# Three work items moved between engines in a slot-pipelined two-layer kernel

## The chip, the cores and the metric

The kernel runs on one core of a Trainium2 chip. The metric is the device time of one execution in microseconds (us). In the profile the engines are PE (TensorE, the matrix engine) with PEld (its weight loads), DVE (VectorE), ACT (ScalarE), POOL (GpSimd) and SP (SyncE, which issues transfers). "L843" is line 843 of the kernel before.

## What is computed

The input is 32 images of 128 channels and 32x32 pixels, in fp32. Two layers follow one another, and both add to a residual stream.

```python
# layer 0
x = x + rnn(_ln_c(x))              # batch norm, w_in, tanhshrink, w_ih, then a scan over all 1024 pixels:
                                   #   h = tanh(xg + h @ w_hh.T), 512 wide; out = h @ w_out.T + b_out
t = to_tokens(x)
t = t + moe(_ln_t(t))              # softmax over 8 experts, top 2, renormalised; expert_out = x @ W_e + b_e
x = from_tokens(t)
# layer 1
x = x + conv_scan(_ln_c(x))        # row by row: row = relu(conv1d_9(x_row + previous row) + bias)
t = to_tokens(x)
t = t + rnn2(_ln_t(t))             # batch norm over all tokens, then y = sigmoid(wx + y @ V.T) over 1024 tokens
x = from_tokens(t)
```

## The kernel before

All data of a stage stays in SBUF (the input is 16 MB, held as X). A first stage (until some 140 us) normalises the input. The last one (from some 3510 us) is the second recurrence. Between them lies the main loop, which this change is about.

**Slots.** The main loop handles groups of 4 pixels (`STEPS`) times 32 images, 128 tokens, in 256 groups. It is software-pipelined by slots: in slot `i`, stage `z` (input projection) works on group `i`, `rnn` on `i-1`, `moe` (output projection, router, experts) on `i-2`, `put` (sum of the experts, normalisation, write back) on `i-3`, `conv` on `i-11`, `ln` on `i-13` and `wx` on `i-14`. Two slots make one iteration of the hardware loop, since the convolution works on two groups at a time: in the odd slot (`s == 1`) GpSimd prepares the convolution's input and VectorE takes the statistics `WXS` of two groups; in the even slot the convolution ends. Each engine has its own program, in a fixed order, and they meet through semaphores alone. All stages are on from slot 14 to slot 255.

**The recurrence.** A slot has four steps. `step(t)` on PE multiplies the last state by `WHH` into the PSUM bank `bPRE[t % 2]` (L827, 16 products, 32 instructions) and then adds the input part of the next step into the other bank (L815). ScalarE takes `tanh` of the bank into `HTOK` (L478), and VectorE transposes it into the state `H` (L620), on which the next step of PE waits. The banks are accumulated into: after each `tanh` the bias `BG` is copied into the bank again (L608, `bias(t)`), on VectorE, behind the transposition.

**The gaps.** Between the steps PE does the other stages. In the first gap, between step 0 and step 1, it does in this order: `z` (L843, four instructions, into `bZ`), the experts' bias (L848, into `bT`), and the output projection `o` (L857, eight instructions, into `bM`). `z` waits for `WXS` of the slot before, since the statistics read the same bank.

**VectorE's slot.** Transposition and bias of step 0; `TC`, the output projection plus residual (L631); `INP`, the tanhshrink (L637, two instructions); transposition and bias of step 1; then the eight experts of the group: products `EPS` lie in two PSUM banks (experts 0 to 3 and 4 to 7), and each is scaled by its gate `GR[:, e]` and added into `ACC` (even experts) or `ACC2` (odd ones), L653 and L651. L671 adds the two. Statistics `ST3`, `MV3` of the `ln` stage are taken in between. Then follow `LTOK` (L674), `ST2`, `MV2` (L678, L680), step 2, `ST1`, `MV1`, `XLT` (L689), the router (`LG`, `MX`, `IX`), step 3, the gates (`GA`, `GB`, `GP`, `GQ`, `GR`, `GTX`, L709 to L722), and `WXS` (L726) in odd slots.

**GpSimd's slot.** The convolution's three operations (L402, L404, L406, odd slots), `gather` (L380, the next `XIN`), `TCH` and `TCL` (L413, L415, two parts of `TC` for the experts' products), then three pairs that turn a variance into a reciprocal deviation: `V3`, `R3` for `LTOK`, `V2`, `R2` for `XLT`, `V1`, `R1` for the router. Even slots end with `T3C` and a copy (L436, L438).

**ScalarE's slot.** `tanh` of step 0, the copy of the experts' bias into `ACC` (L483), two `tanh` for `z` (L488, `TH`), steps 1 and 2, the convolution's relu (L495), the router's `exp` (`EX`, L500), which waits for `MX`, step 3's `tanh` behind it, and three copies `X`, `CI`, `LC` (L504 to L516).

PE's waits in the rest of a slot: the first instruction of `moe` in the third gap (L905) waits for `LTOK`, and the experts' products (L878) wait for L671 (`comb_done`), since they write over the banks that the sum reads.

Of the kernel before, what the change touches and what calls it, by code (L numbers as in the profile page):

```python
# [46 lines left out]
def metaformer(nc, x, w_inT, b_in, w_ihT, b_ih, w_hhT, b_hh, w_outT, b_out, gamma0, beta0,  # L47
# [8 lines left out]
    with ctx:  # L56
# [3 lines left out]
        def sem(name):  # L60
# [9 lines left out]
        WIN = sb("WIN", [128, RIN])  # L70
# [39 lines left out]
        XLT = sb("XLT", [128, C])  # L110
        LTOK = sb("LTOK", [128, C])
        T3C = sb("T3C", [128, 2 * TOK])
# [29 lines left out]
        FWS, FWST = T3C[:, 0:C], ACC  # L142
        XS = CI[:, :, :, :].rearrange("p a b w -> p (a b w)").rearrange("p (u n) -> p u n", u=4)
# [30 lines left out]
                             "y2", "added", "stored"))  # L174
        zero_ready, banks_open, shift_ready = sem("zero_ready"), sem("banks_open"), sem("shift_ready")
# [147 lines left out]
        def _(pool):  # L323
# [65 lines left out]
            def slot(i, s, on, nxt):  # L389
# [21 lines left out]
                if "moe" in on:  # L411
                    wait_first(pool, tc_ready, o + 1, pool_waits)
                    nc.gpsimd.tensor_copy(TCH[:, :], TC[:, :]).then_inc(tch_ready, 1)  # L413
                    pool.wait_ge(tch_ready, o + 1)
                    nc.gpsimd.tensor_tensor(TCL[:, :], TC[:, :], TCH[:, :], ALU.subtract).then_inc(tcl_ready, 1)  # L415
                if "ln" in on:
                    wait_first(pool, mv3_ready, l + 1, pool_waits)
                    nc.gpsimd.tensor_scalar(V3[:, :], MV3[:, 1:2], EPS_T, None, ALU.add).then_inc(pv3, 1)
                    pool.wait_ge(pv3, l + 1)
                    nc.gpsimd.tensor_tensor(R3[:, :], V3[:, :], NHALF[:, 0:1], ALU.pow).then_inc(r3_ready, 1)  # L420
# [28 lines left out]
        def _(act):  # L449
# [20 lines left out]
            skewed(act, normed, evict, 3)  # L470

            def slot(i, s, on, nxt):
                g, o, n, q, l = i - 1, i - LAG["moe"], i - LAG["put"], i - LAG["conv"], i - LAG["ln"]

                def step(t):
                    if "rnn" in on:
                        act.wait_ge(pre_ready, STEPS * g + t + 1)
                        nc.scalar.activation(HTOK[:, :], bPRE[t % 2][:, 0:128], ACT.Tanh).then_inc(tanh_done, 1)  # L478
                step(0)
                if "put" in on:  # L480
                    act.wait_ge(acc_ps, n + 1)
# [55 lines left out]
        def _(dve):  # L537
# [65 lines left out]
            dve.wait_ge(bias_in, 1)  # L603
            dve.wait_ge(pre_open, 1)

            def bias(t):

                nc.vector.tensor_copy(bPRE[t % 2][:, 0:128], BG[:, :]).then_inc(bias_ready, 1)  # L608

            for t in range(2):  # L610
                bias(t)

            def slot(i, s, on, nxt):
                g, o, n, l, w = i - 1, i - LAG["moe"], i - LAG["put"], i - LAG["ln"], i - LAG["wx"]

                def state(t):

                    if "rnn" in on:
# [3 lines left out]
                        bias(t)  # L622

                state(0)
                if "moe" in on:
# [7 lines left out]
                        BOUT[:, 0:1], src.rearrange("p b s -> p s b"), ALU.add, ALU.add).then_inc(tc_ready, 1)  # L633
                if "z" in on:
# [6 lines left out]
                state(1)  # L641

                def experts(es):

                    for e in es:
                        src = EPS_BANKS[e // 4][:, (e % 4) * C:(e % 4 + 1) * C]
                        acc = (ACC, ACC2)[e % 2]
                        if e >= 2:
                            dve.wait_ge(comb, NE * n + e - 1)
                        if e == 1:  # L650
                            ins = nc.vector.tensor_scalar(ACC2[:, :], src, GR[:, 1:2], None, ALU.mult)  # L651
                        else:
                            ins = nc.vector.scalar_tensor_tensor(acc[:, :], src, GR[:, e:e + 1], acc[:, :], ALU.mult, ALU.add)  # L653
                        ins.then_inc(comb, 1)

                if "put" in on:
                    dve.wait_ge(acc_sb, n + 1)
                    dve.wait_ge(moe_ps, n + 1)
                    experts(range(0, 3))
# [3 lines left out]
                if "put" in on:  # L663
                    experts(range(3, 4))
                if "ln" in on:
                    wait_first(dve, st3, l + 1, dve_waits)
                    nc.vector.bn_aggr(MV3[:, :], ST3[:, :]).then_inc(mv3_ready, 1)
                if "put" in on:
                    experts(range(4, NE))
                    dve.wait_ge(comb, NE * n + NE)  # L670
                    nc.vector.tensor_tensor(ACC[:, :], ACC[:, :], ACC2[:, :], ALU.add).then_inc(comb_done, 1)  # L671
                if "ln" in on:
                    dve.wait_ge(r3_ready, l + 1)
                    nc.vector.tensor_scalar(LTOK[:, :], bT[:, 256:256 + C], MV3[:, 0:1], R3[:, 0:1],  # L674
                                            ALU.subtract, ALU.mult).then_inc(l_tok, 1)
                if "put" in on:
# [83 lines left out]
        def _(pe):  # L760
# [43 lines left out]
            def slot(i, s, on, nxt):  # L804
# [33 lines left out]
                if "z" in on:  # L838
                    pe.wait_ge(xin_ready, i + 1)
                    if "wx" in on:  # L840
                        pe.wait_ge(wxs, w >> 1)
                    for k in range(KI):
                        last = mm(bZ[:, k * TOK:(k + 1) * TOK], WINS[:, k * 128:(k + 1) * 128], XIN[:, s, :],  # L843
                                  start=True, stop=True)
                    last.then_inc(z_ps, 1)
                if "put" in on:
                    pe.wait_ge(gt_sb, n + 1)
                    mm(bT[:, 0:C], GTX[:, :], EB4[:, :], start=False, stop=True, skip_group_check=True).then_inc(acc_ps, 1)  # L848
                if "moe" in on:
# [9 lines left out]
                    last.then_inc(o_ps, 1)  # L859
                step(1)  # L860
# [39 lines left out]
                if "moe" in on:  # L900
# [124 lines left out]
```

## Time and profile before

| | |
|---|---|
| median of 3 runs | 4270.56 us (4266.59 to 4275.50) |
| the profiled execution | 4266.21 us |
| its span | 4264.5 us |
| mean granted clock of PE | 0.987 |
| busy: PE, PEld, DVE, ACT, POOL | 94%, 75%, 62%, 27%, 32% |
| the main loop with all stages on | some 340 to 3416 us |

A row of the timeline gives the start in us from the span's start, the duration, the engine, the line, the operation with its tiles and shapes, the number of instructions merged, and in brackets the idle time of the engine before it with what ended it. Ends of matmuls are modelled, and consecutive ones overlap: one group of matmuls starts before the record of the group ahead of it ends. Where times of a slot are given relative to its start, the start is that of its first L827.

### The profile page before, as it was taken

What the parts mean: (1) busy time and instruction counts of PE and PEld (TensorE: products, weight loads), DVE (VectorE), ACT (ScalarE), POOL (GpSimd) and SP (SyncE); (2) the same over time, 40 slices, a digit from 0 to 9 for tenths busy, and PEclk for the clock granted to TensorE, in tenths of its full rate; (3) what the DMA queues carried; (4) which work ended last, traced back from release to release, by engine and by line L of the source; (5) the groups of instructions that cost most, each with busy time, mean ns of one, the idle gap of its engine ahead of it and who ended that gap; (6) DMA issues with size and microseconds to landing.
All of it is one profiled execution on the core that took longest, in us unless ns stands there. A gap on an engine that the chain in (4) does not pass through costs nothing.

```text
span 4264.5 us, 177778 instructions
## 1 busy us (share of the span) xinstructions
PE 3994.5 (94%) x64922; PEld 3204.4 (75%) x64922; DVE 2623.6 (62%) x11735; ACT 1146.0 (27%) x4290; POOL 1362.9 (32%) x3105
## 2 busy tenths in 40 slices
PE   5789999999999999999999999999999979999998
PEld 4578888888787888878878888788888865666665
DVE  7677777777777777777777777777777741111111
ACT  7422222222222222222222222222222212222222
POOL 5323333333333333333333333333333330000000
PEclk8899999999999999999999999999999988999999
DMA  4100000000000000000000000000000000211111
GB/s 153 47 7 11 10 10 10 10 10 10 10 10 10 10 10 10 10 10 10 10 10 10 10 10 10 10 14 10 10 10 10 5 20 21 64 39 44 44 44 49
DMA packets 218878, 87.90 MB, mean 21 GB/s; under 512 B 139952, under 2 KB 205904, under 8 KB 218704
## 3 DMA queue, kind: packets, MB, share of 16 engines
q1 hardware_dynamic: 215168, 83.91, 7.6%
q10 hardware_dynamic: 3664, 3.37, 0.2%
q8 instruction: 29, 0.48, 0.0%
q14 instruction: 17, 0.14, 0.0%
HBM read 53.70 MB, written 33.55 MB: 20 GB/s over the span
## 4 chain that ended last, share of the span: by engine, by line
PE 46%; DVE 32%; issue 12%; POOL 5%; DVEq 4%; ACT 0%; ACTq 0%; POOLq 0%
DVE ACC L653 9%; PE bank L966 7%; PE bank L953 7%; PE bank L827 7%; PE bank L857 5%; PE bank L878 4%; PE bank L843 4%; PE bank L949 4%; PE bank L815 3%; DVE INP L637 2%; DVE bank L608 2%; DVE LTOK L674 2%; POOL R L430 2%; DVE H L620 2%; DVE ACC L671 2%
## 5 line engine op out<-in xcount | busy, mean ns | idle before, releaser
L827 PE MATMUL bank<-WHH,H 128*32 128x128 f32 x32768 | 1107.7, 276 | 10.3 <-DVE H L620 10.3
L827 PEld LDWEIGHTS bank<-WHH,H 128*32 128x32 f32 x32768 | 832.7, 109 | 219.9 <-issue 93.0
L815 PE MATMUL bank<-WIH,INP 128*32 128x128 f32 x16384 | 635.7, 273 | 1.4 <-DVE INP L637 1.4
L478 ACT ACTIVATE HTOK<-bank 128x128 f32<-128x128 f32 x1024 | 278.7, 272 | 1035.5 <-PE bank L827 1034.7
L653 DVE SCALAR_TENSOR_TENSOR ACC<-bank,GR,ACC 128x128 f32<-128x128 f32 x1792 | 542.8, 340 | 0.6 <-ACT ACC L483 0.6
L966 PEld LDWEIGHTS bank<-Y,VT 128*128 128x128 f32 x2048 | 310.7, 189 | 251.1 <-ACT Y L528 251.1
L815 PEld LDWEIGHTS bank<-WIH,INP 128*32 128x32 f32 x16384 | 468.9, 110 | 1.8 <-DVE INP L637 1.7
L953 PE MATMUL bank<-INP 128*128 128x384 bf16 (+1 forms) x1546 | 456.1, 351 | 0.5 <-DVE ACC L739 0.5
L743 DVE TENSOR_SCALAR bank<-INP,SH 128x512 f32<-128x512 f32 x66 | 49.7, 754 | 617.2 <-ACT Y L528 616.0
L966 PE MATMUL bank<-Y,VT 128*128 128x32 f32 x2048 | 411.3, 283 | 0.9 <-ACT Y L528 0.9
L631 DVE SCALAR_TENSOR_TENSOR TC<-bank,BOUT,XR 128x128 f32<-128x128 f32 x256 | 116.0, 453 | 479.5 <-PE bank L857 479.5
L885 PE MATMUL bank<-CCL,CWH 128*128 128x256 f32 x1152 | 366.6, 318 | 1.6 <-POOL CCL L406 1.6
L885 PE MATMUL bank<-CCH,CWH 128*128 128x256 f32 x1152 | 360.6, 313 | 7.9 <-POOL CCH L404 7.9
L413 POOL CAST TCH<-TC 128x128 fp32r<-128x128 f32 x256 | 75.1, 293 | 852.2 <-DVE TC L631 849.6
L528 ACT ACTIVATE Y<-bank 128x32 f32<-128x32 f32 x1024 | 201.8, 197 | 516.5 <-PE bank L966 516.5
L885 PE MATMUL bank<-CCH,CWL 128*128 128x256 f32 x1152 | 340.2, 295 | 0.0
L620 DVE STREAM_TRANSPOSE H<-HTOK 128x128 f32<-128x128 f32 x1024 | 315.7, 308 | 23.5 <-ACT HTOK L478 12.4
L500 ACT ACTIVATE EX<-MX 128x1 f32<-128x1 f32 x256 | 75.5, 295 | 796.0 <-DVE MX L696 796.0
L843 PE MATMUL bank<-XIN,WINS 128*128 128x128 f32 x1024 | 182.5, 301 | 109.0 <-DVE WXS L726 109.0
L608 DVE COPY bank<-BG 128x128 f32<-128x128 f32 x1026 | 274.2, 267 | 1.5 <-PE bank L801 1.4
L857 PE MATMUL bank<-H,WOUT 128*128 128x128 f32 x2048 | 270.5, 275 | 0.0
L885 PEld LDWEIGHTS bank<-CCL,CWH 128*128 128x128 f32 x1152 | 222.8, 193 | 51.5 <-issue 48.8
(143 smaller groups left out, 7403.9 us busy)
## 6 DMA issues: line engine op xcount, KB each, us to landing
CI<-in_x SPq DMA_DIRECT2D x64, 256.0 KB, 2.8
XR<-in_x SPq DMA_DIRECT2D x32, 512.0 KB, 5.3
lt_rows<-LC SPq DMA_DIRECT2D x256, 64.0 KB, 1.6
XR<-lt_rows SPq DMA_DIRECT2D x32, 512.0 KB, 3.2
out<-X SPq DMA_DIRECT2D x8, 2048.0 KB, 8.7
WHH<-in_w_hhT ACTq DMA_DIRECT2D x1, 1024.0 KB
X<-in_conv_w ACTq DMA_DIRECT2D x1, 576.0 KB
WIH<-in_w_ihT ACTq DMA_DIRECT2D x1, 512.0 KB
```

The source lines that it names most:

```text
L478: nc.scalar.activation(HTOK[:, :], bPRE[t % 2][:, 0:128], ACT.Tanh).then_inc(tanh_done, 1)
L528: nc.scalar.activation(YS[:, w, :], bank[w // 16][:, (w % 16) * B:(w % 16 + 1) * B], ACT.Sigmoid).then_inc(y2, 1)
L608: nc.vector.tensor_copy(bPRE[t % 2][:, 0:128], BG[:, :]).then_inc(bias_ready, 1)
L620: nc.vector.transpose(H[:, 1 - s, :, t, :], HTOK[:, :].rearrange("p (k i) -> p k i", k=KH)).then_inc(h_sb, 1)
L653: ins = nc.vector.scalar_tensor_tensor(acc[:, :], src, GR[:, e:e + 1], acc[:, :], ALU.mult, ALU.add)
L815: mm(pre[B * j:B * j + B, 0:128].rearrange("p (k i) -> p k i", k=KH), INP[:, par, k, t * B:(t + 1) * B], of_group(WIH[:, k, :], j), start= ...
L827: last = mm(bPRE[t % 2][B * j:B * j + B, 0:128].rearrange("p (k i) -> p k i", k=KH), H[:, ph, k, pt, :], of_group(WHH[:, k, :], j), start= ...
L843: last = mm(bZ[:, k * TOK:(k + 1) * TOK], WINS[:, k * 128:(k + 1) * 128], XIN[:, s, :], start=True, stop=True)
L857: last = mm(bM[:, 0:TOK], WOUT[:, k, :], H[:, s, k, :, :].rearrange("p s b -> p (s b)"), start=(k == 0), stop=(k == KH - 1))
L885: last = mm(bC[:, 0:2 * TOK].rearrange("p (b w) -> p b w", w=WW), w4[:, at * C:(at + 1) * C], tok[:, :, at:at + WW], start=(k == 0), stop= ...
L953: return mm(to[:, 0:cols], ZERO[:, 0:128], ZERO[:, 0:cols], start=True, stop=True)
L966: mm(bank[w // 16][:, (w % 16) * B:(w % 16 + 1) * B], VT[:, :], YS[:, (w - 1) % WW, :], start=False, stop=True, skip_group_check=True).the ...
```

## The change

Four things change.

1. **The first gap on PE** is now `o` (L857), experts' bias (L848), `z` (L843).
2. **The bias copies** (L608) move from VectorE to ScalarE, right behind each `tanh`.
3. **Four of the eight experts** (4 to 7) are scaled by ScalarE into a new SBUF tile `PROD` (four activations with the gate as scale, ahead of the copy into `ACC`), and summed by GpSimd in two additions, behind `TCL` and ahead of `V3`. VectorE adds the result in as it takes expert 1.
4. **VectorE's order**: experts 0 and 2 now stand ahead of step 1's transposition and `INP` behind it; experts 1 and 3 follow `MV3`; `LTOK` stands ahead of the sum of `ACC` and `ACC2`.

`XLT` shares its buffer with `ACC2`, and `WIN` with `T3C`, to make room for `PROD`.

```diff
-        XLT = sb("XLT", [128, C])
+        XLT = ACC2
+        PROD = sb("PROD", [128, NE // 2, C])
+        WIN = T3C
@@ gpsimd, slot, behind TCL, ahead of V3 @@
+                if "put" in on:
+                    wait_first(pool, prod, n + 1, pool_waits)
+                    nc.gpsimd.tensor_tensor(PROD[:, 0:2, :], PROD[:, 0:2, :], PROD[:, 2:4, :], ALU.add
+                                            ).then_inc(prod_sum, 1)
+                    pool.wait_ge(prod_sum, n + 1)
+                    nc.gpsimd.tensor_tensor(PROD[:, 0, :], PROD[:, 0, :], PROD[:, 1, :], ALU.add
+                                            ).then_inc(prod_ready, 1)
@@ scalar, slot @@
                         nc.scalar.activation(HTOK[:, :], bPRE[t % 2][:, 0:128], ACT.Tanh).then_inc(tanh_done, 1)
+                        act.wait_ge(tanh_done, STEPS * g + t + 1)
+                        bias(t)
                 step(0)
                 if "put" in on:
+                    act.wait_ge(moe_ps, n + 1)
+                    act.wait_ge(gr_ready, n + 1)
+                    act.wait_ge(comb_done, n)
+                    for e in range(NE // 2, NE):
+                        last = nc.scalar.activation(PROD[:, e - NE // 2, :],
+                                                    EPS_BANKS[1][:, (e - NE // 2) * C:(e - NE // 2 + 1) * C],
+                                                    ACT.Copy, scale=GR[:, e:e + 1])
+                    last.then_inc(prod, 1)
                     act.wait_ge(acc_ps, n + 1)
@@ vector, slot @@
                                             ).then_inc(h_sb, 1)
-                        bias(t)
+                def experts(es):
+                    half = NE // 2
+                    for e in es:
+                        src = EPS_BANKS[0][:, e * C:(e + 1) * C]
+                        acc = (ACC, ACC2)[e % 2]
+                        more = acc[:, :]
+                        if e == 1:
+                            dve.wait_ge(prod_ready, n + 1)
+                            more = PROD[:, 0, :]
+                        elif e >= 2:
+                            dve.wait_ge(comb, half * n + {2: 1, 3: 3}[e])
+                        nc.vector.scalar_tensor_tensor(acc[:, :], src, GR[:, e:e + 1], more, ALU.mult, ALU.add
+                                                       ).then_inc(comb, 1)
+                if "put" in on:
+                    dve.wait_ge(acc_sb, n + 1)
+                    dve.wait_ge(moe_ps, n + 1)
+                    experts((0, 2))
+                state(1)
                 if "z" in on:
                     ...
-                state(1)
-                if "put" in on:
-                    experts(range(0, 3))
                 if "ln" in on:
                     nc.vector.bn_stats(ST3[:, :], bT[:, 256:256 + C]).then_inc(st3, 1)
-                if "put" in on:
-                    experts(range(3, 4))
                     nc.vector.bn_aggr(MV3[:, :], ST3[:, :]).then_inc(mv3_ready, 1)
                 if "put" in on:
-                    experts(range(4, NE))
-                    nc.vector.tensor_tensor(ACC[:, :], ACC[:, :], ACC2[:, :], ALU.add).then_inc(comb_done, 1)
+                    experts((1, 3))
                 (LTOK)
+                if "put" in on:
+                    dve.wait_ge(comb, NE // 2 * n + NE // 2)
+                    nc.vector.tensor_tensor(ACC[:, :], ACC[:, :], ACC2[:, :], ALU.add).then_inc(comb_done, 1)
@@ tensor, slot, between step(0) and step(1) @@
-                (z) (experts' bias) (o)
+                (o) (experts' bias) (z)
@@ tensor, slot, ahead of the experts' products @@
                         pe.wait_ge(comb_done, n + 1)
+                        pe.wait_ge(prod, n + 1)
```

## Rows read from the trace of the kernel before

**Rows 1.** Costliest groups: VectorE's bias copies, busy us, mean ns, idle before.

```profile
L608 DVE COPY bank<-BG 128x128 f32<-128x128 f32 x1026 | 274.2, 267 | 1.5 <-PE bank L801 1.4
```

**Rows 2.** Windows: length; PE, PEld, DVE, ACT, POOL busy (instructions); PE's clock; DMA.

```profile
340.00:3416.00 3076.00, 2941.64 (x55676) 2470.89 (x55675) 2205.84 (x10134) 762.54 (x2743) 1187.55 (x2740) 1.00 0.05 10
```

**Rows 3.** Waits of PE in the whole span: total us, times, longest.

```profile
PE bank L843 <- DVE WXS L726: 109.0, 120, 1.1
...
PE bank L905 <- DVE LTOK L674: 27.4, 121, 1.7
```

**Rows 4.** Timeline, PE, an odd and an even slot: start, us, operation, idle.

```profile
2007.58 1.08 PE L827 MATMUL bank<-WHH,H 128*32 128x128 f32 x32
...
2009.02 0.71 PE L843 MATMUL bank<-XIN,WINS 128*128 128x128 f32 x4
...
2009.80 1.06 PE L857 MATMUL bank<-H,WOUT 128*128 128x128 f32 x8
...
2019.76 0.27 PE L931 MATMUL bank<-IDRW,XLT 128*128 128x128 f32 x1
...
2019.98 1.08 PE L827 MATMUL bank<-WHH,H 128*32 128x128 f32 x32
...
2022.40 0.71 PE L843 MATMUL bank<-XIN,WINS 128*128 128x128 f32 x4 [0.90 <-DVE WXS L726]
...
2033.37 1.08 PE L827 MATMUL bank<-WHH,H 128*32 128x128 f32 x32
```

**Rows 5.** Timeline, DVE, the odd slot.

```profile
2011.53 0.45 DVE L631 SCALAR_TENSOR_TENSOR TC<-bank,BOUT,XR 128x128 f32<-128x128 f32 x1 [1.83 <-PE bank L857]
...
2014.13 1.12 DVE L653 SCALAR_TENSOR_TENSOR ACC<-bank,GR,ACC 128x128 f32<-128x128 f32 x4
...
2015.29 0.29 DVE L671 TENSOR_TENSOR ACC<-ACC 128x128 f32<-128x128 f32 x1
...
2015.50 0.40 DVE L674 TENSOR_SCALAR LTOK<-bank,MV,R 128x128 f32<-128x128 f32 x1
...
2016.25 0.18 DVE L680 BATCH_NORM_AGGREGATE MV<-ST 128x2 f32<-128x6 f32 x1 [0.15 <-DVE ST L678]
...
2019.61 0.31 DVE L620 STREAM_TRANSPOSE H<-HTOK 128x128 f32<-128x128 f32 x1
...
2021.91 0.43 DVE L726 BATCH_NORM_STATS2 WXS<-bank 128x256 f32 x1 [0.24 <-issue]
```

**Rows 6.** Timeline, POOL, the odd slot.

```profile
2009.55 0.73 POOL L402 TENSOR_TENSOR CI<-CI,Y  x1 [2.02 <-ACT CI L506]
...
2011.04 0.73 POOL L406 TENSOR_TENSOR CCL<-CI,CCH 128x256 fp32r<-128x256 f32 x1 [0.19 <-POOL CCH L404]
...
2011.72 0.41 POOL L380 COPY XIN<-X 128x128 f32 x1
...
2012.52 0.46 POOL L415 TENSOR_TENSOR TCL<-TC,TCH 128x128 fp32r<-128x128 f32 x1
...
2014.40 0.22 POOL L418 TENSOR_SCALAR V<-MV 128x1 f32<-128x1 f32 x1 [1.42 <-DVE MV L667]
...
2017.89 0.57 POOL L430 TENSOR_TENSOR R<-V,NHALF 128x1 f32<-128x1 f32 x1
```

**Rows 7.** Timeline, ACT, the odd slot.

```profile
2008.72 0.28 ACT L478 ACTIVATE HTOK<-bank 128x128 f32<-128x128 f32 x1
...
2010.16 0.63 ACT L488 ACTIVATE TH<-bank,ZB 128x128 f32<-128x128 f32 x2
...
2019.27 0.26 ACT L478 ACTIVATE HTOK<-bank 128x128 f32<-128x128 f32 x1
```

**Rows 8.** Timeline, POOL and DVE, at the first convolution.

```profile
280.55 0.73 POOL L402 TENSOR_TENSOR CI<-CI,Y 128x256 f32<-128x256 f32 x1 [1.79 <-ACT CI L506]
280.58 0.73 DVE L709 TENSOR_SCALAR GA<-IOTA,IXF,G 128x8 f32<-128x8 f32 x1
```

**Rows 9.** Timeline, PE, a slot before the convolution starts.

```profile
264.43 0.50 PE L878 MATMUL bank<-EWH,TCH 128*128 128x512 f32 x1 [0.62 <-DVE ACC L671]
```

More of the change, by code:

```diff
@@ L69, in metaformer @@
         WIH = sb("WIH", [128, KI, RH])
-        WIN = sb("WIN", [128, RIN])
         WINS = sb("WINS", [128, RIN])
@@ L174, in metaformer @@
                              "y2", "added", "stored"))
+        prod, prod_sum, prod_ready = sem("prod"), sem("prod_sum"), sem("prod_ready")
         zero_ready, banks_open, shift_ready = sem("zero_ready"), sem("banks_open"), sem("shift_ready")
@@ L470, in _, with bias @@
             skewed(act, normed, evict, 3)
+            act.wait_ge(bias_in, 1)
+            act.wait_ge(pre_open, 1)
+            def bias(t):
+                nc.scalar.copy(bPRE[t % 2][:, 0:128], BG[:, :]).then_inc(bias_ready, 1)
+            for t in range(2):
+                bias(t)
             def slot(i, s, on, nxt):
@@ L478, in step @@
                         nc.scalar.activation(HTOK[:, :], bPRE[t % 2][:, 0:128], ACT.Tanh).then_inc(tanh_done, 1)
+                        act.wait_ge(tanh_done, STEPS * g + t + 1)
+                        bias(t)
                 step(0)
                 if "put" in on:
+                    act.wait_ge(moe_ps, n + 1)
[6 more added lines that the diff above has]
+                    last.then_inc(prod, 1)
                     act.wait_ge(acc_ps, n + 1)
@@ L602, in _ @@
             dve.wait_ge(quad_ready, 1)
[L603 to L610, printed above, removed]
-                bias(t)
             def slot(i, s, on, nxt):
@@ L621, in state @@
                                             ).then_inc(h_sb, 1)
-                        bias(t)
                 state(0)
@@ L640, in slot @@
                     last.then_inc(inp_ready, 1)
-                state(1)
[L643 to L654, printed above, removed]
-                if "put" in on:
-                    dve.wait_ge(acc_sb, n + 1)
-                    dve.wait_ge(moe_ps, n + 1)
-                    experts(range(0, 3))
                 if "ln" in on:
@@ L662, in slot @@
                     nc.vector.bn_stats(ST3[:, :], bT[:, 256:256 + C]).then_inc(st3, 1)
-                if "put" in on:
-                    experts(range(3, 4))
-                if "ln" in on:
                     wait_first(dve, st3, l + 1, dve_waits)
@@ L668, in slot @@
                 if "put" in on:
-                    experts(range(4, NE))
-                    dve.wait_ge(comb, NE * n + NE)
-                    nc.vector.tensor_tensor(ACC[:, :], ACC[:, :], ACC2[:, :], ALU.add).then_inc(comb_done, 1)
+                    experts((1, 3))
                 if "ln" in on:
@@ L837, in slot @@
                 step(0)
[L838 to L848, printed above, removed]
                 if "moe" in on:
@@ L859, in slot @@
                     last.then_inc(o_ps, 1)
+                if "put" in on:
+                    pe.wait_ge(gt_sb, n + 1)
+                    mm(bT[:, 0:C], GTX[:, :], EB4[:, :], start=False, stop=True, skip_group_check=True).then_inc(acc_ps, 1)
+                if "z" in on:
+                    pe.wait_ge(xin_ready, i + 1)
+                    if "wx" in on:
+                        pe.wait_ge(wxs, w >> 1)
+                    for k in range(KI):
+                        last = mm(bZ[:, k * TOK:(k + 1) * TOK], WINS[:, k * 128:(k + 1) * 128], XIN[:, s, :],
+                                  start=True, stop=True)
+                    last.then_inc(z_ps, 1)
                 step(1)
```

## The prediction

> **What bounds the kernel now.** I read the span first, then the windows over the main loop, the waits of PE, and the timeline of two neighbouring slots. The profiled execution took 4266.2 us, 1.7 more than its span. The main loop with all stages on fills 3076 us of it, PE is busy for 2942 us of these at full clock, and VectorE for 2206 [rows 2]. So at most 4% is to be had there, and all the rest of PE's work stays. Of PE's waits two belong to this loop: `z` (L843) for the statistics `WXS`, 109.0 us in 120 cases, and L905 for `LTOK`, 27.4 us in 121 [rows 3]. In the timeline an odd slot starts at 2007.58, the even one at 2019.98, the next odd one at 2033.37 [rows 4]: 12.40 and 13.39 us, a pair 25.79. In the odd slot `z` starts 1.44 us after the slot does; in the even one 2.42 us, so the wait costs 0.98. There is a third, hidden one: L931 starts 0.22 us ahead of the next slot's first L827 [rows 4], about half of which (an estimate; bounds 0 and 0.22) is its own time. The rest is a wait for the state of step 3, whose transposition starts at 2019.61 and ends at 2019.92 [rows 5], 0.06 ahead of L827.
>
> PE's floor for a pair is then 25.79 - 0.98 - 0.23 (27.4 / 121) - 2 x 0.11 = 24.36 us: 12.29 in the odd slot, 12.07 in the even.
>
> What holds the transposition is a chain through three engines: the eight experts, L671, `MV2` (2016.25), GpSimd's two pairs until `R1` ends at 2018.46 [rows 6], the router, `EX` on ScalarE, and step 3's `tanh` behind it at 2019.27 [rows 7]. The same chain goes on through the gates to `WXS`, which ends at 2022.34, 0.06 ahead of `z` [rows 4, 5]. PE is nearly full and this chain is nearly as long as a slot, so a gain needs both.
>
> **The change, part by part.** Times below are from the slot's first L827.
>
> *First gap.* PE's work is the same, its order is new. `z` now comes 1.2 us later (behind `o`, 0.98, and L848, 0.23; L843 to L857 is 0.78 for `z` and L848 together, so `z` alone is 0.55, and L857 to the next step 0.98, an estimate from this slot's sequence): at 2.65 rather than 1.44. `WXS` ended 2.36 after the start of the even slot, so its wait goes, all 0.98 of it, even with nothing else changed. `o` starts 0.78 earlier; `TC` on VectorE follows from 3.95 to 3.17 and ends at 3.62 [rows 4, 5]. `o` waits for the copies `CI` and `LC` on ScalarE; the convolution's L402 follows `CI` and starts at 1.97, so `CI` was done well ahead. I take no wait, 0.1 as its upper bound.
>
> *Bias copies.* Four leave VectorE for ScalarE. Of their 0.27 us each [rows 1] some 0.2 is the engine's (consecutive operations overlap), and only the ones between the transposition of step 1 and `MV3`, and between that of step 3 and the gates, lie on the chain. ScalarE is 25% busy [rows 2]. The nearest row is its own `tanh` of the same shape between the same memories in reverse, 0.28 [rows 7]; bounds 0.2 and 0.5. The bank is needed one step later, so it is covered: the copy ends some 0.6 after the `tanh` starts, and L815 into that bank starts over 2 us after. If step 0's is late it pushes the activations below.
>
> *Four activations.* Step 0's `tanh` starts at 1.14 [rows 7]; bias copy from 1.5 to 1.75. The activations need `GR`, computed ahead of `WXS`, which starts 1.93 after the even slot does [rows 4, 5]; I take 1.5 (an estimate), and 1.9 as the latest. Two `TH` take 0.63, so 0.37 for the first and 0.26 for each more [rows 7]: 1.15 for four, from 1.85 to 3.0. Queued behind them are the copy into `ACC`, `TH` (`z` ends at 3.36, so 3.43 to 4.06), and the `tanh` of step 1, not due before 4.35. So 0.3 of room; at 0.37 each (no overlap) the room is just gone. Nothing on the path.
>
> *GpSimd's additions.* One of 128x256 and one of 128x128. The nearest rows are L402, 0.73, and L415, 0.46 [rows 6]; with two gaps of 0.08 (an estimate; L406's is 0.19, the upper bound) 1.35 in all, or 1.57. In the odd slot the convolution's three operations end at 4.19 and `gather` at 4.55; the cast and `TCL` ended 0.85 after `gather`, at 5.40 [rows 6]. Additions then until 6.75, and `V3` at 6.83. Before, `V3` started at 6.82 [rows 6], held by `MV3`: so the free time of 1.4 us ahead of it is just used up.
>
> The Trainium skill speaks against this step: "GPSIMD Engine Reference", Engine selection, gives GpSimd about twice VectorE's time for element-wise work with two inputs. Here L415 (0.46) against L671 (0.29) is 1.6 times. At twice, by an estimate from the page, the two additions would take some 0.3 longer, and the pair below 24.9 instead of 24.6.
>
> *VectorE.* Between step 1's transposition and `MV3` stood the bias copy, four experts at 0.26 ((1.12 - 0.33) / 3, [rows 5]); now `INP`, 0.52. Experts 0 and 2 fit between `TC` and the transposition. So `MV3` is 0.18 + 1.04 - 0.52 = 0.7 earlier, less about 0.1 for its dependence on `ST3`, and could let `V3` start at 6.2.
>
> **Odd slot.** `V3` 6.83 (GpSimd's queue), `R3` ends at 7.70 (0.22 + 0.08 + 0.57), `LTOK` 7.74, the sum of `ACC` and `ACC2` 0.32 later (0.40 less the 0.08 by which L671 and L674 overlap), 8.06. Expert 3 is done at 7.5. `MV2` starts 0.75 after the last operation ahead of `ST2` (2015.50 to 2016.25): 8.81, against 8.67 now. The rest of the chain is unchanged and 0.14 later: the slot takes 12.54.
>
> **Even slot.** No convolution ahead: `TCL` starts 0.54 after `TC` ends [rows 5, 6], 4.16 to 4.62, additions until 5.97, `V3` 6.2 with `MV3`, `LTOK` 7.11, sum 7.43, `MV2` 8.18, 0.49 earlier than now. The state of step 3 is ready at 12.34 - 0.49 = 11.85, below PE's floor of 12.07, which decides. L905 follows `LTOK` (7.5) at 8.2: its wait goes too.
>
> **Sum.** A pair 12.54 + 12.07 = 24.61, down 1.18; times 120 pairs [rows 3] is 141 us. Slots before the convolution (about ten) are bound by VectorE; there the products wait 0.62 us for the sum [rows 9], which comes 0.3 earlier: 3 us. 4266.2 - 144 = 4122 for the profiled execution. The median of the runs is 0.1% above it; so 4127, which I round to 4128. Start, end and second recurrence are untouched.
>
> **Rivals.**
>
> *A. PE's floor in both slots (15%).* For it: odd slots miss the floor by only 0.25 in my sum. Against: the GpSimd queue has no room. 1.43 x 120 + 3 = 175, some 4096.
>
> *B. GpSimd's chain is longer than its rows (20%).* The two engines get in each other's way. At the first convolution VectorE's L709 took 0.73 while L402 ran beside it from 280.55 [rows 8]; its usual duration is 0.28. One such collision on the chain in each odd slot costs about 0.5 x 120 = 60: 4188. Against: in the steady slots `TCL` ran from 2012.52 beside VectorE's work with no such stretch, and the additions meet `INP` and `ST3`, which read PSUM.
>
> The Trainium skill's "SBUF — State Buffer", "SBUF: two separate sides", has the rule: the two share a pair of ports, held by one instruction at a time, when VectorE's has two SBUF inputs or a two-port mode. By it, the trace's row is explained, and the sum L671 would be the one to be hit; it stands after `R3`, when GpSimd waits.
>
> *C. The wait only moves (5%).* `o` now stands first and waits for ScalarE, or L905 and L878 wait for a later `LTOK` and sum, about 1.1 in the odd slot. Then the time stays at 4271. Against: the chain's parts above, of which none is that large.
>
> *D. Slower (6%).* GpSimd becomes the bound of every slot: its queue holds the three reciprocals on which `LTOK`, `XLT` and the router wait. From additions 1.2 us longer per odd slot (2.5 instead of 1.35), or 0.6 over the room in both, the gain is gone; at 2 us the time is 4270 + 0.8 x 120 = 4366. For it only rows 8.
>
> **How the numbers follow.** My own case has 54%, with 4110 to 4160 as its range (a tenth of a us per slot either way, and the bounds of ScalarE's prices). The range, 4092 to 4195, reaches down to A and up to B; the bounds of the gaps (0.22 x 120 = 26) and of the wait at `o` (0.1 x 240 = 24) lie inside. A measurement here tells 0.2% (9 us) from no change. Faster: 54 + 15 + 20 and small parts, 0.90; same 0.03; slower 0.07.
>
> **What the profile after would show.** PE's wait for `WXS` gone from the list. Odd slots longer than even ones (12.5 and 12.1), where even ones are longer now. In odd slots `V3` right behind the second addition with no idle time; four activations of about 0.37, the last ended by 3.1; `TC` at 3.2. L905 without wait. The prediction fails if the additions exceed 0.73 and 0.46, if ScalarE's `tanh` of step 1 starts later than 0.07 after its bank, if VectorE's small operations stretch beside GpSimd, or if PE waits at `o`.

## The result and the profile after

The changed kernel takes 4068.57 us (median of 4 runs, 4064.26 to 4071.27); the kernel before, run beside it, 4269.86. The ratio is 0.9526 [0.951, 0.9543]: 201 us faster, where 142 were forecast, and below the low end of the stated range. The profiled execution took 4069.05 us, its span is 4067.0.

The waits of PE after, in the order of [rows 3]: total us, times, longest.

```profile
PE bank L788 <- ACT XR L471: 51.2, 47, 9.5
PE bank L903 <- POOL CCH L406: 8.0, 4, 2.0
PE bank L845 <- DVE H L639: 7.7, 21, 0.5
```

Both waits of [rows 3] have left the list. What heads it now belongs to the first stage; the main loop has none above 8.0 us. The window over the main loop with all stages on answers to [rows 2]:

```profile
331.00:3137.00 2806.00, 2805.88 (x54167) 2390.00 (x54167) 1862.80 (x8001) 1265.51 (x4524) 1414.38 (x3131) 1.00 0.05 11
```

PE is busy for 2805.88 of 2806.00 us, at the full granted clock. The record shows no time in which PE waits; that none is hidden in it either is tested in the third experiment below. The parts 4 and 5 of the page say the same (chain that ended last; costliest groups):

```profile
PE 92%; DVE 3%; issue 2%; POOL 2%; ACT 0%; ACTq 0%; DVEq 0%; POOLq 0%
...
L485 ACT COPY bank<-BG 128x128 f32<-128x128 f32 x1026 | 276.3, 269 | 45.7 <-PE bank L819 13.2
L505 ACT ACTIVATE PROD<-bank,GR 128x128 f32<-128x128 f32 x1024 | 292.2, 368 | 3.4 <-issue 2.9
```

In the timeline of PE an even slot starts at 2003.46, the odd one behind it at 2015.38 and the next at 2027.66: 11.92 and 12.28 us, a pair 24.20, where it was 25.79 in [rows 4]. (By the starts of the experts' bias in all slots it was 25.80.) Their rows, the counterparts of [rows 4]:

```profile
2003.46 0.75 PE L845 MATMUL bank<-WHH,H 128*32 128x128 f32 x20
...
2006.12 0.61 PE L875 MATMUL bank<-XIN,WINS 128*128 128x128 f32 x4
...
2009.68 1.08 PE L845 MATMUL bank<-WHH,H 128*32 128x128 f32 x32
...
2011.47 0.40 PE L923 MATMUL bank<-IDRW,TC 128*128 128x136 f32 x2
2011.61 0.48 PE L896 MATMUL bank<-EWH,TCH 128*128 128x512 f32 x1
...
2015.17 0.27 PE L950 MATMUL bank<-IDRW,ACC 128*128 128x128 f32 x1
2015.38 1.08 PE L845 MATMUL bank<-WHH,H 128*32 128x128 f32 x32
...
2018.04 0.61 PE L875 MATMUL bank<-XIN,WINS 128*128 128x128 f32 x4
...
2027.66 0.41 PE L845 MATMUL bank<-WHH,H 128*32 128x128 f32 x6
```

`z` (L875) starts 2.66 us after either slot's start, so the even slot no longer waits for `WXS`. The other engines in the odd slot, first GpSimd's timeline (the counterparts of [rows 6], with `V3` of the even slot ahead of them):

```profile
2009.67 0.22 POOL L427 TENSOR_SCALAR V<-MV 128x1 f32<-128x1 f32 x1 [0.23 <-DVE MV L684]
...
2017.36 0.73 POOL L404 TENSOR_TENSOR CI<-CI,Y  x1 [2.11 <-ACT CI L534]
...
2019.53 0.41 POOL L382 COPY XIN<-X 128x128 f32 x1
2019.89 0.29 POOL L415 CAST TCH<-TC 128x128 fp32r<-128x128 f32 x1
2020.26 0.47 POOL L417 TENSOR_TENSOR TCL<-TC,TCH 128x128 fp32r<-128x128 f32 x1
2020.68 0.74 POOL L420 TENSOR_TENSOR PROD<-PROD 128x256 f32<-128x256 f32 x1
2021.50 0.46 POOL L423 TENSOR_TENSOR PROD<-PROD 128x128 f32<-128x128 f32 x1
2021.92 0.22 POOL L427 TENSOR_SCALAR V<-MV 128x1 f32<-128x1 f32 x1
```

then VectorE's (those of [rows 5]):

```profile
2018.66 0.45 DVE L649 SCALAR_TENSOR_TENSOR TC<-bank,BOUT,XR 128x128 f32<-128x128 f32 x1 [1.52 <-PE bank L864]
...
2023.16 0.28 DVE L693 TENSOR_TENSOR ACC<-ACC 128x128 f32<-128x128 f32 x1
...
2023.92 0.18 DVE L698 BATCH_NORM_AGGREGATE MV<-ST 128x2 f32<-128x6 f32 x1 [0.15 <-DVE ST L696]
...
2027.22 0.31 DVE L639 STREAM_TRANSPOSE H<-HTOK 128x128 f32<-128x128 f32 x1
```

and ScalarE's (those of [rows 7]):

```profile
2016.83 0.27 ACT L485 COPY bank<-BG 128x128 f32<-128x128 f32 x1
2017.04 1.14 ACT L505 ACTIVATE PROD<-bank,GR 128x128 f32<-128x128 f32 x4
...
2018.69 0.63 ACT L516 ACTIVATE TH<-bank,ZB 128x128 f32<-128x128 f32 x2 [0.18 <-PE bank L875]
2019.73 0.28 ACT L496 ACTIVATE HTOK<-bank 128x128 f32<-128x128 f32 x1 [0.41 <-PE bank L845]
```

GpSimd runs from L404 into `V3` (L427) without a pause, as forecast, but `V3` starts 6.54 after the slot, not 6.83. VectorE's `MV2` (L698) is at 8.54 and step 3's state is ready 12.15 after the start (2027.53), 0.13 ahead of the next slot's first matmul. ScalarE does all four activations in 1.14 and has a pause of 0.41 ahead of step 1's `tanh`.

Between the first and the last of the 256 slots (start to start of the experts' bias) lay 3276.9 us before and 3073.3 after: -203.6. Of it 120 x 1.60 = 192 are the pairs, some 6 the eight slots ahead of the convolution (11.93 to 11.2 each), the rest the slots in which stages come on and go off. From the last one to the span's end it was 800.5 and is 806.0: +5.5. In all -198, with a span 197.5 shorter (these are two profiled executions; the medians are 201 apart).

### The profile page after: what moved, and what is told of

It is laid out like the page before. It is cut to its first block, busy times and chain, and to the rows that moved or that the text cites. A ratio compares the mean times of both kernels' runs of the same rounds, so it can differ in the third digit from the quotient of the medians.

```text
span 4067.0 us, 177941 instructions
## 1 busy us (share of the span) xinstructions
PE 3938.4 (97%) x64922; PEld 3194.1 (79%) x64922; DVE 2308.0 (57%) x9685; ACT 1724.3 (42%) x6340; POOL 1649.3 (41%) x3617
## 4 chain that ended last, share of the span: by engine, by line
PE 92%; DVE 3%; issue 2%; POOL 2%; ACT 0%; ACTq 0%; DVEq 0%; POOLq 0%
PE bank L845 25%; PE bank L903 12%; PE bank L833 11%; PE bank L896 8%; PE bank L972 7%; PE bank L985 7%; PE bank L864 7%; PE bank L968 4%; PE bank L875 3%; PE bank L939 3%; PE bank L884 2%; PE bank L923 1%; PE bank L869 1%; DVE STX L577 1%; PE bank L946 1%
## 5 line engine op out<-in xcount | busy, mean ns | idle before, releaser
L864 PE MATMUL bank<-H,WOUT 128*128 128x128 f32 x2048 | 296.5, 288 | 0.9 <-ACT LC L544 0.9
L485 ACT COPY bank<-BG 128x128 f32<-128x128 f32 x1026 | 276.3, 269 | 45.7 <-PE bank L819 13.2
L505 ACT ACTIVATE PROD<-bank,GR 128x128 f32<-128x128 f32 x1024 | 292.2, 368 | 3.4 <-issue 2.9
L864 PEld LDWEIGHTS bank<-H,WOUT 128*128 128x128 f32 x2048 | 247.8, 191 | 51.7 <-issue 27.2
L665 DVE SCALAR_TENSOR_TENSOR ACC<-bank,GR,ACC 128x128 f32<-128x128 f32 x768 | 268.5, 350 | 20.9 <-ACT ACC L511 2.2
```

The costliest lines, as they stand in the source:

```text
L485: nc.scalar.copy(bPRE[t % 2][:, 0:128], BG[:, :]).then_inc(bias_ready, 1)
L505: last = nc.scalar.activation(PROD[:, e - NE // 2, :], EPS_BANKS[1][:, (e - NE // 2) * C:(e - NE // 2 + 1) * C], ACT.Copy, scale=GR[:, e:e ...
L864: last = mm(bM[:, 0:TOK], WOUT[:, k, :], H[:, s, k, :, :].rearrange("p s b -> p (s b)"), start=(k == 0), stop=(k == KH - 1))
```

## The experiments

Each kernel ran beside the kernel before; its ratio is to that. "Pair" is an odd and an even slot by the starts of the experts' bias, as measured over the steady slots. Line numbers shift by a few from kernel to kernel. The diffs are shortened: names in parentheses and lines such as `step 3: tanh` stand for the blocks of code that they name.

**1. The parts, alone and in pairs.** Six kernels complete a table of the three parts: gap order (G), bias copies on ScalarE (B), and experts with VectorE's new order (E). E bundles points 3 and 4 of the change, which were not tested apart.

`e1_gap_only`, the kernel before with

```diff
-                (z) (experts' bias) (o)
+                (o) (experts' bias) (z)
```

> The kernel before with part 1 alone: the first gap on PE in the new order (o, experts' bias, z); bias copies and all eight experts stay on VectorE. My theory: the wait of z for WXS (0.98 us in each even slot) is the largest piece and goes by the order alone; TC comes 0.78 us earlier, so expert sums end some 0.2 us earlier and most of L905's wait goes as well; a pair of slots takes some 24.6 us instead of 25.79, 120 x 1.2 = 144 us less: about 4126 us, ratio 0.966. Rival 1 (VectorE is the bound): the chain of step 3's state is as long as before, the wait moves from z to the first step of the slot, and the time falls by less than 40 us (above 4230). Rival 2 (all three parts are needed): about half, 4190.

Measured 4117.08 us, 0.9643 [0.9627, 0.9659]; slots 12.28 and 12.25, a pair 24.53. As expected: the order of three items alone gives three quarters of what all parts give together. Its PE rows at the third gap of an even slot, and the `LTOK` ahead of L905 (timeline):

```profile
2014.83 1.08 PE L827 MATMUL bank<-WHH,H 128*32 128x128 f32 x32
...
2016.36 0.41 DVE L674 TENSOR_SCALAR LTOK<-bank,MV,R 128x128 f32<-128x128 f32 x1
2016.82 0.50 PE L905 MATMUL bank<-IDRW,TC 128*128 128x136 f32 x2
2017.07 0.48 PE L878 MATMUL bank<-EWH,TCH 128*128 128x512 f32 x1
...
2018.41 0.43 PE L827 MATMUL bank<-WHH,H 128*32 128x128 f32 x8
```

L905 has no idle time noted here (its record has 0.04, too little to be printed), and yet step 2 to step 3 takes 3.58 us, where the changed kernel takes 2012.95 - 2009.68 = 3.27. It is a wait all the same: `LTOK` ends at 2016.77, 0.05 ahead of L905, and so it does in every steady even slot of this kernel, where it ends 0.48 ahead in the changed one.

`e2_bias_only`, the kernel before with

```diff
@@ scalar, behind each tanh (the first two copies, ahead of the loop, move too) @@
+                        act.wait_ge(tanh_done, STEPS * g + t + 1)
+                        nc.scalar.copy(bPRE[t % 2][:, 0:128], BG[:, :]).then_inc(bias_ready, 1)
@@ vector, behind each transposition @@
-                        bias(t)
```

> The kernel before with part 2 alone: the four bias copies per slot on ScalarE. My theory: VectorE's chain is some 0.4 us shorter per slot, z still waits for WXS but 0.4 us less; a pair takes about 25.3 us, 4210 us in all, ratio 0.986. Rival (bias copies never lay on the path): within 0.3% of before, 4270. Rival (ScalarE's copy is slow or late): slower than 4275.

Measured 4175.21 us, 0.9783 [0.9767, 0.9799]; 12.21 and 12.80, a pair 25.01. More than expected. Its waits of PE:

```profile
PE bank L844 <- DVE WXS L727: 52.8, 120, 0.5
```

The wait for `WXS` fell from 109.0 to 52.8, by 0.47 per even slot. That fits two copies of some 0.2 each in the chain to `WXS`; which ones was not tested.

`e3_experts_only`, the changed kernel with the old gap and the bias on VectorE:

```diff
-                (o) (experts' bias) (z)
+                (z) (experts' bias) (o)
@@ vector, behind each transposition; the copy behind ScalarE's tanh goes @@
+                        bias(t)
```

> The kernel after with parts 1 and 2 undone: only four experts on ScalarE and GpSimd and VectorE's new order; PE's old first gap, bias copies on VectorE. My theory: z, experts' bias, o in the old order keep TC late, GpSimd's additions follow TC and TCL, so the expert sum comes no earlier than before: 25.8 us per pair in steady slots, 4260 to 4272 us, ratio 0.998 to 1.000. Rival (the title's part is what gains: VectorE relieved by 1.1 us per slot): 4150 or less.

Measured 4263.04 us, 0.9986 [0.9976, 0.9995]; 12.43 and 13.30, a pair 25.73. As expected: alone it is worth almost nothing. Its waits of PE:

```profile
PE bank L860 <- DVE WXS L743: 96.4, 120, 0.9
...
PE bank L844 <- DVE H L637: 43.0, 142, 1.0
```

What is saved at `WXS`, and at L905, comes back as a wait for the state `H` of step 3 (the table below has the sizes).

`e4_gap_and_bias`: both edits of the first two, on the kernel before.

> The kernel before with parts 1 and 2, all eight experts on VectorE. My theory: a pair takes about 24.4 us against 24.20 of the kernel after, so 4090 to 4100 us, ratio 0.959: the experts' move brings only the last 20 to 30 us. Rival (the experts' move carries at least a third of the gain): 4135 or more.

Measured 4089.67 us, 0.9582 [0.9566, 0.9598]; 12.28 and 12.05, a pair 24.33. As expected.

`e5_no_gap_order`: the changed kernel with the old gap.

```diff
-                (o) (experts' bias) (z)
+                (z) (experts' bias) (o)
```

> The kernel after with part 1 undone (first gap again z, experts' bias, o). My theory: TC is 0.78 us later and z waits for WXS again; a pair takes 25.3 to 25.5 us against 24.20, so 4200 to 4225 us. The bias copies alone gave 25.01 us per pair; by my theory this kernel is worse than that one, since the experts' detour over ScalarE and GpSimd sits behind the late TC. Rival (parts add up independently: experts' part 0.05, bias 0.79): 24.95 us, about 4160.

Measured 4196.89 us, 0.9827 [0.981, 0.9843]; 12.25 and 12.95, a pair 25.20: just under what was expected, and slower than the bias copies alone. Its waits of PE:

```profile
PE bank L861 <- DVE WXS L744: 71.0, 120, 0.7
PE bank L845 <- DVE H L639: 29.4, 136, 0.6
```

`e6_no_bias`: the changed kernel with the bias copies back on VectorE.

```diff
@@ vector, behind each transposition; the copy behind ScalarE's tanh goes @@
+                        bias(t)
```

> The kernel after with part 2 undone (bias copies on VectorE behind the transpositions). My theory: odd slots stay at 12.28 us or rise to 12.35, even ones rise from 11.92 to some 12.2, since step 3's state comes 0.3 us later; 4100 us. Rival (new order and experts' move suffice, even slots stay at 11.92): 4070.

Measured 4097.72 us, 0.9595 [0.9579, 0.9611]; 12.29 and 12.13, a pair 24.42. As expected.

The last three columns say where each kernel loses time against the changed one. They are differences of the distances between the starts of PE's steps, with the same instructions between them, per pair of slots (medians over 110 steady pairs): step 0 to step 1 (`z` and its wait for `WXS`), step 2 to step 3 (L905 and its wait for `LTOK`), and step 3 to the next slot's step 0 (the wait for the state `H`).

| parts | us | pair | at `z` | at L905 | at the state |
|---|---|---|---|---|---|
| none | 4269.86 | 25.80 | 0.98 | 0.60 | 0.02 |
| G | 4117.08 | 24.53 | 0 | 0.31 | 0.02 |
| B | 4175.21 | 25.01 | 0.51 | 0.29 | 0 |
| E | 4263.04 | 25.73 | 0.87 | 0.18 | 0.48 |
| G, B | 4089.67 | 24.33 | 0 | 0.13 | 0 |
| G, E | 4097.72 | 24.42 | 0 | 0 | 0.21 |
| B, E | 4196.89 | 25.20 | 0.66 | 0.09 | 0.24 |
| all | 4068.57 | 24.20 | 0 | 0 | 0 |

The gains of the parts don't add: 1.27 + 0.79 + 0.07 = 2.13 a pair, where all three give 1.60. G alone removes the whole wait of `z` and leaves 0.31 at L905. B takes that down to 0.13, and E takes away the rest: this is all of E's gain beside G and B. Beside B alone E costs 0.19: 0.20 less at L905, but 0.15 more at `z` and 0.24 at the state.

**2. How much room GpSimd has.** `e7_pool_extra`, the changed kernel with one addition more on GpSimd, into an own tile that nobody reads:

```diff
                                             ).then_inc(prod_ready, 1)
+                    nc.gpsimd.tensor_tensor(PADX[:, :], TCH[:, :].bitcast(F32), TCH[:, :].bitcast(F32), ALU.add)
```

> The kernel after with one more GpSimd addition of 128x128 (0.46 us) ahead of V3 in every slot; it adds TCH to itself into a tile that nothing reads. It measures the room in GpSimd's queue. My theory: in odd slots the room is 0.05 to 0.15 us, they become 12.28 + 0.3 to 0.4; in even slots V3 waits 0.23 us for MV3 anyway, they become 11.92 + 0.1 to 0.2; in all +50 to +70 us, 4125 us. Rival (PE alone sets both slots, the chain has 0.5 us of room): unchanged, 4070. Rival (the chain has no room at all): +0.46 and +0.23 per pair, +83 us, 4152.

Measured 4101.78 us, 0.9604 [0.9588, 0.962]; 12.55 (+0.27) and 11.93 (+0.01). From its timeline of GpSimd and its waits of PE:

```profile
2016.75 0.46 POOL L424 TENSOR_TENSOR PROD<-PROD 128x128 f32<-128x128 f32 x1
2017.17 0.40 POOL L426 TENSOR_TENSOR PADX<-TCH 128x128 f32<-128x128 f32 x1
2017.53 0.22 POOL L429 TENSOR_SCALAR V<-MV 128x1 f32<-128x1 f32 x1
```

```profile
PE bank L847 <- DVE H L641: 30.3, 141, 0.5
```

The addition took 0.40 and put `V3` 0.36 later than it would stand (0.78 after the start of L424, 0.42 without it). The odd slot grew by 0.27 of it, the even one by 0.01. So in the changed kernel GpSimd's chain has some 0.1 us of room in odd slots: it is not what sets the slot, but it is next. In even slots `V3` waited 0.23 us for `MV3` (the row at 2009.67 above), so most of the addition went into that pause. The cost was smaller than expected (33 us more than the changed kernel, where 50 to 70 were expected): the even slots had more room than I gave them, and the addition took 0.40, not 0.46.

**3. Is there a hidden wait at the slot's end?** `e8_step3_early`, the changed kernel with step 3's `tanh` ahead of `EX`, and its transposition ahead of the index search:

```diff
@@ scalar @@
+                step 3: tanh
                     act.wait_ge(mx_ready, o + 1)
                     nc.scalar.activation(EX[:, :], MX[:, 0:1], ACT.Exp, scale=-1.0, bias=MX[:, 1:2]).then_inc(e_ready, 1)
-                step(3)
+                bias(3)
@@ vector @@
                 (MX)
+                state(3)
                 (IX, IXF, DN)
-                state(3)
```

> The kernel after with step 3's tanh ahead of the router's exp on ScalarE and step 3's transposition ahead of MAX_INDEX on VectorE, so that the state of step 3 is ready some 0.4 us earlier in each slot. Theory A (PE's own work is the floor in both slots, 12.28 and 11.92, and the 0.21 us between the last transpose and step 0 is its own): both slots unchanged within 0.02 us, the slots before the convolution 0.2 to 0.4 us shorter, 4064 to 4069 us. Theory B (the state still holds step 0, since it comes 0.13 us ahead of it): 0.05 to 0.1 us shorter per slot, 4045 to 4055 us.

Measured 4066.49 us, 0.9524 [0.9508, 0.954]; the steady slots 12.28 and 11.92, unchanged, as theory A has it; the slots ahead of the convolution 10.59, 0.6 shorter, where at most 0.4 was expected. From its timeline, the end of an odd slot:

```profile
2009.59 0.31 DVE L644 STREAM_TRANSPOSE H<-HTOK 128x128 f32<-128x128 f32 x1
...
2010.36 0.27 PE L956 MATMUL bank<-IDRW,ACC 128*128 128x128 f32 x1
...
2010.56 0.42 PE L851 MATMUL bank<-WHH,H 128*32 128x128 f32 x8
```

The state is ready at 2009.90, 0.66 ahead of the step that needs it, and the distance from the slot's last matmul to that step is still 0.20. So the 0.22 of [rows 4] is PE's own, and 12.28 and 11.92 are PE's floor, for this order of its work.

**4. Was the chain the limit before?** `e9_ltok_first`, the kernel before with `LTOK` (L674) ahead of the sum (L671):

```diff
+                (LTOK)
                 if "put" in on:
                     dve.wait_ge(comb, NE * n + NE)
                     nc.vector.tensor_tensor(ACC[:, :], ACC[:, :], ACC2[:, :], ALU.add).then_inc(comb_done, 1)
-                (LTOK)
```

> The kernel before with one swap on VectorE: LTOK ahead of the sum of ACC and ACC2. LTOK comes some 0.18 us earlier (R3 is ready at 2015.28, LTOK started at 2015.50), the sum and all that follows it 0.11 us later. Theory A (slots of before are held by the chain through the sum, MV2, the reciprocals, the router, step 3's state and WXS, and PE's wait at L905 is paid out of the same time): 0.1 us longer per slot, +10 to +30 us, 4280 to 4300. Theory B (each of PE's waits counts by itself, as my prediction and the tally of the result add them): L905's wait and its exposed weight load shrink by 0.1 to 0.2 us per slot, 25 to 40 us less, 4230 to 4245.

Measured 4309.14 us, 1.0094 [1.0078, 1.0109]; 12.55 and 13.52, a pair 26.07. Its waits of PE:

```profile
PE bank L844 <- DVE WXS L727: 108.7, 120, 1.1
PE bank L828 <- DVE H L620: 64.8, 264, 0.8
```

L905's wait has gone from the list, but not from the kernel: step 2 to step 3 of the even slot takes 3.57 us, 0.18 less than before, and 3.28 in the odd one, 0.11 less. Both slots are longer by 0.13 and 0.14 even so, since the wait for the state grew by 0.33 and 0.25. The lengthening is about what the swap adds from the start of the last four experts to `ST2` (2022.16 - 2020.33 = 1.83, where the kernel before has 1.69). So in the kernel before the chain through the sum held both slots with no room: what was taken off PE's wait at L905 alone gave nothing, and the chain's length passed through one for one. The direction was right; the size came out above what was expected, some 7 us of it behind the loop (807.7 against 800.5), where the granted clock was lower (see the fifth experiment).

**5. The second recurrence.** `e10_step3_warm`: as `e8_step3_early`, with 14 matmuls on PE behind the last slot, into a free bank.

```diff
+            for _ in range(14):
+                mm(EPS_BANKS[1][:, :], TCH[:, :], EWH[:, 0:512], start=True, stop=True)
```

> The kernel of e8 (step 3's tanh and transposition earlier) with 14 matmuls of 512 columns, from real tiles into a bank that nothing reads any more, between the main loop and the wait for the second layer's weights, where PE idles 5.7 us. If the low granted clock at the start of the second recurrence (0.58 over 20 us in the kernel after) comes from this idle time, the stretch from the last slot to the end falls from 802 to 808 us to under 800, and the time to 4055 to 4062 us. Otherwise the time is that of e8, 4066 us.

Measured 4062.98 us, 0.9511 [0.9498, 0.9524]. The first 20 us from the recurrence's first product on, in the kernel before, in the changed one, in `e8_step3_early` and in this one, one fence each:

```profile
3533.50:3553.50 20.00, 19.12 (x108) 12.88 (x107) 1.71 (x2) 6.01 (x25) 0.00 (x0) 0.81 0.08 27
```

```profile
3331.40:3351.40 20.00, 19.12 (x82) 15.26 (x82) 1.70 (x2) 4.84 (x19) 0.00 (x0) 0.50 0.03 9
```

```profile
3325.90:3345.90 20.00, 19.12 (x108) 12.89 (x108) 1.70 (x2) 6.01 (x25) 0.00 (x0) 0.81 0.08 27
```

```profile
3327.00:3347.00 20.00, 18.90 (x81) 15.26 (x82) 1.70 (x2) 4.84 (x19) 0.00 (x0) 0.50 0.04 9
```

The granted clock is the column before the last two. Over this stretch it was 0.81 before and in `e8_step3_early`, where PE did 108 matmuls, and 0.50 in the changed kernel and in this one, the lower of its two levels (1.2 GHz) throughout, with 82 and 81 matmuls. From the first product to the span's end it took 731.0 and 731.8 us in the first pair, 735.6 and 734.9 in the second. The added matmuls cured nothing: the stretch from the last slot to the end is 805.4 us, not under 800, and 801.6 in `e8_step3_early`, which differs by them alone. In the 20 us ahead of the first product PE was busy for 12.9 us in this kernel, and for 8.0 to 8.5 in the other three. Over all kernels the time from the last slot to the end lies between 800 and 809 us. What decides it stays open: there is one profiled execution of each kernel, so it can differ from run to run as well as from kernel to kernel. The kernel's ratio overlaps with those of `e8_step3_early` and of the change, so it is the best median of this study and no proven gain over the changed kernel.

## Why the prediction was wrong

The gain per pair was 1.60 us instead of 1.18. The two large waits were seen and went away, but two terms of the sum were mis-sized: PE's floor, above all the price of L905's wait (0.23 a pair, measured 0.60), and GpSimd's queue, which was taken for the limit of the odd slot (12.54) and is not (12.28, PE's own). The steps, one by one.

**The wait of `z`: right.** 0.98 per pair is gone, with `z` at 2.66 (forecast 2.65).

**L905's wait: the term was mis-sized.** I priced it as 27.4 / 121 = 0.23, the idle time that PE's record shows. It was worth 0.60 per pair: 0.49 in the even slot and 0.11 in the odd one (medians; the table above). Start to start the stretch from step 2 to step 3 of an even slot was 2030.93 - 2027.18 = 3.75 us before and is 3.27 now, with the same instructions: 0.48 in this slot. Start to start is what counts, for two reasons that the rows show (of the kernel before, the rest of that stretch is L885's last matmul at 2028.85, L905 at 2029.34 and L878 at 2029.59). The record of the matmul ahead of the wait reaches into the next one's time (their ends are modelled), which hides some 0.16 of the pause: L885's last matmul started at 2028.85, and with no wait the group follows 0.12 behind it (2023.62 to 2023.74 in the changed kernel), so 0.37 was lost where 0.21 is noted. And the weights: in the changed kernel L923's load starts 0.12 ahead of its first matmul, while before both start at 2029.34, and from there to the first product L878 it took 0.25 instead of 0.14. The rows of PEld, before and after:

```profile
2029.34 0.30 PEld L905 LDWEIGHTS bank<-IDRW,TC 128*128 128x128 f32 x2 [0.41 <-DVE LTOK L674]
```

```profile
2023.62 0.31 PEld L923 LDWEIGHTS bank<-IDRW,TC 128*128 128x128 f32 x2
```

The second part held in odd slots too (3.39 before, 3.28 now), where no wait was on the list at all; there too `LTOK` ended only 0.05 ahead of L905, and its load and its matmul started together.

The Trainium skill's "TensorE: Matmul & The Clock Gate", "Architectural detail: the array is 16× 32×32, not 1× 128×128", says that PE's queue can pull a weight load ahead of matmuls in flight. The trace agrees with it: the load is 0.12 ahead where the group does not wait, and not ahead where it does.

**The third, hidden wait: 0.01, not 0.11.** I took 0.11 off each slot for it. The distance, 0.22 before, is 0.21 after and 0.20 in `e8_step3_early`, where the state is early. Together: a floor of 12.42 - 0.14 = 12.28 (0.11 of it at L905) and 13.38 - 0.98 - 0.48 = 11.92, where I had 12.29 and 12.07. Two errors of opposite sign made the odd slot's floor look right, which was luck; the even slot's was 0.15 too high.

**GpSimd's queue decides the odd slot: wrong, by 0.26.** This is the step that carried most of the miss, 0.26 of 0.41 per pair. The durations were right (0.73 and 0.46 forecast; 0.74 and 0.46), the distances were not. `TCL` to the first addition is 0.42 us, start to start, and the second addition to `V3` is 0.42 too: less than the 0.47 and 0.46 of the first one's own record, where I had added a gap of 0.08 each time. That makes 0.12 twice, and the cast and `TCL` were done 0.05 sooner. Only between the two additions, where the second waits for the first, did the gap hold (0.82 for 0.74). `V3` came 0.29 earlier than forecast, `MV2` 0.27, and the chain is done at 12.15: under PE's 12.28, which decides. `e7_pool_extra` shows that the forecast was near the edge all the same: some 0.1 more and GpSimd would have set the slot.

**Even slot: PE's floor decides.** Right in kind: `V3` starts at 6.21, where 6.2 was forecast, and has 0.23 idle ahead of it. For the size see the floor above.

**ScalarE: right.** Four activations in 1.14 (forecast 1.15), bias copies 0.27, no wait at `o`, none at step 1's `tanh`.

**Collisions (rival B): none in the steady slots.** Between 450 and 3000 us no operation of VectorE in the changed kernel is over 0.12 us longer than the median of its line. Of the sum, which I had named as the one to be hit, L693 shows 0.28 us, against 0.29 in [rows 5]. GpSimd's addition of the same shape took 0.46, 1.6 times that. The Trainium skill's "GPSIMD Engine Reference", "4.1 Engine selection", gives about twice. At this size the trace does not agree with it. One collision was made by an edit: in `e8_step3_early` VectorE's cast `IXF` took 0.41 us instead of 0.17 in 77 of 227 steady slots, each time starting 0.01 to 0.02 us after GpSimd's copy `X<-T3C`, and the slots were no longer for it:

```profile
2010.04 0.40 POOL L447 COPY X<-T3C 128x256 f32 x1 [0.18 <-POOL T3C L445]
2010.06 0.41 DVE L726 CAST IXF<-IX 128x8 f32<-128x8 uint32 x1
```

**Rival A is what happened**, and I gave it 15%. Its time was mis-sized by the same floor: 4096 with a pair of 24.36, against 24.20. The 0.16 x 120 = 19 us account for most of the 27 between it and the result. So with GpSimd's chain right the forecast would have been 4096, inside my range; that the result lies below the range is due to the floor, and the largest error in the floor is the price of L905's wait.

**Early slots and tail.** The slots ahead of the convolution are shorter by 0.7 each, not 0.3, which is 3 us more than forecast: I had counted only the experts there, and alone they brought nothing (11.98 to 12.35, where the kernel before has 11.93); the slots went to 11.64 with the bias copies alone, to 11.76 with the gap's order alone, to 11.46 with both and to 11.2 with the experts on top. The 5.5 us behind the loop were not foreseen and go the other way; 4.6 of them lie in the second recurrence, whose first 20 us ran at a granted clock of 0.50 and not 0.81. Sum: -192 - 6 - 5 + 5.5 = -198, where the 5 is what is left of the loop's 203.6, in the slots in which stages come on and go off.

**What the edits are worth** was not asked in the prediction in that form, but my sum took the chain and PE as two separate limits. The table bears that out. Before, both stood at the same place: `e9_ltok_first` shows the chain with no room, `e1_gap_only` reaches PE's floor in odd slots (12.28) by order alone. Why E is a loss beside B without G: `WXS` and the state come later by more than L905 gains. Through which instruction they come later was not taken apart.

## What to carry to other kernels

Price a wait of PE by the distance between the starts of two steps with the same instructions, with the wait and without, and not by the idle time of its row: here 0.48 against 0.23, and 0.11 where the row showed none. Compare such distances over all kernels of a study: they say where each edit gains and where it loses. When an engine is nearly full and a chain is as long as the slot, the gains of single edits neither add nor tell the sign of an edit in company, so work out each side's floor first and take the larger; the same edit (E) cost 0.19 a pair in one company and gained 0.13 in another. Count the room of a queue in pitches of that queue (start to start of neighbours), not in durations plus a guessed gap.

## What was not expected of the hardware

- PE's row can hide a wait: in `e1_gap_only` L905 has no idle time noted, and the stretch is 3.58 instead of 3.27 us. With G and B together (`e4_gap_and_bias`) the record has no idle time at all, and the stretch is still 0.13 longer: the weight load starts with the group instead of 0.11 ahead of it.
- Operations on GpSimd that don't depend on one another start before the record of the one ahead has ended (0.47 long, 0.42 apart); one that waits for the one ahead starts later (L404 to L406: 0.18 of idle time).
- Four activations with a scale from SBUF take 368 ns each by their mean and 1.14 us together, a pitch of 0.26.
- In the first 20 us of the second recurrence the granted clock was 0.50 in two kernels and 0.81 in two others, with the same work, and 14 added matmuls ahead of it did not raise it.
